# Weights of the second product: loaded, scaled, rounded and transposed in the second stage instead of the first

### Which function is being tuned?

```python
r_t = 0.9 * r_(t-1) + ctx_t * ctx_t          # scan over the batch rows of each 512 x 512 block
x   = x + layernorm(x) * r
y   = layernorm(x)
# FFN on quantized values; the scale of an activation is one maximum over the whole tensor
h   = relu(quant_linear(y, w1, b1))          # y: uint8 range, w1: int8 range per row, b1: integer units
x   = x + quant_linear(h, w2, b2)            # same for h, w2 and b2
```

### What does the change do?

The quarters of w1 are handled at every fourth batch of stage 1 (4, 8, 12, 16), where before a quarter of w1 or w2 came at every second. The quarters of w2 are loaded in stage 2 at the ends of batches 5 to 8, into two parked places that are free by then. Two batches later (pair 1 of batches 7 to 10) VectorE takes the row maxima, and GpSimd rounds the quarter straight into the place in w2T where its transpose will stand. At pair 6 of batches 8 to 11 TensorE transposes it into the two PSUM banks that also serve the transposes of x, and one copy on VectorE puts it back over itself. ScalarE has no part in it.

```diff
+W2_AT = 5
     def weights_at(j):
-        m = j // 2 - 1
-        return [m] if j % 2 == 0 and 0 <= m < len(quarters) else []
+        k = j // 4 - 1
+        return [k] if j % 4 == 0 and 0 <= k < NQ else []
...
+        w2_stage = [arena[:, (8 + n) * ROW:(9 + n) * ROW] for n in range(2)]
...
+        def w2_quarter(k):
+            return w2T[:, :, k * P:(k + 1) * P]
...
+            def load_w2(k):
+                if k < 2:
+                    sp.wait_ge(x_scaled, (w2_place[k] + 1) * NI)
+                    x2_is_stored(sp, parked[k + 1])
                 else:
+                    sp.wait_ge(w_int, NQ + k - 1)
+                sp.dma_start(w2_stage[k % 2], w2_rows[:, k, :]).then_inc(w_loaded[k % 2], 16)
...
+                if 0 <= b - W2_AT < NQ:
+                    load_w2(b - W2_AT)          # sync: after the stores of batch b
...
+            def round_w2(k):                     # gpsimd, after all of stage 1
+                gp.wait_ge(w_scale, NQ + k + 1)
+                gp.tensor_scalar(w2_quarter(k), w2_stage[k % 2].rearrange("p (a f) -> p a f", a=NF), isw[1][:, k:k + 1],
+                                 UNIT, ALU.mult, ALU.mult).then_inc(w_int, 1)
...
+            def keep_w2(k):                      # vector
+                dve.wait_ge(w_turned, 2 * NQ + k + 1)
+                dve.tensor_copy(w2_quarter(k), tp_banks.rearrange("p (a f) -> p a f", a=NF)).then_inc(w_kept, 1)
...
                     max_sums(b, q)
+                    if q == 1 and 0 <= b - W2_AT - 2 < NQ:
+                        weight_scales(1, b - W2_AT - 2)
+                    if q == 6 and 0 <= b - W2_AT - 3 < NQ:
+                        keep_w2(b - W2_AT - 3)
...
+            def turn_w2(k, b):                   # tensor
+                pe.wait_ge(w_int, NQ + k + 1)
+                pe.wait_ge(xq_kept, b + 2)
+                for n in range(NF):
+                    last = pe.transpose(tp_banks[:, n * P:(n + 1) * P], w2T[:, n, k * P:(k + 1) * P], ident_b[:, :])
+                last.then_inc(w_turned, 1)
...
                     if q == 2 and b + 1 < NB:
+                        if 0 <= b - 1 - W2_AT - 3 < NQ:
+                            pe.wait_ge(w_kept, 2 * NQ + b - 1 - W2_AT - 2)
                         turn_x(b + 1)
+                    if q == 6 and 0 <= b - W2_AT - 3 < NQ:
+                        turn_w2(b - W2_AT - 3, b)
                     hidden(b, q)
```

More of the change, by code:

```diff
@@ L85, in build @@
     y_group = {j: g for g, js in enumerate(y_groups) for j in js}
-    quarters = [(w, k) for w in range(2) for k in range(4)]
+    NQ = 4
     scans, tiles = [(0, 0)], []
@@ L203, in build @@
         w_ints = [arena[:, 7 * ROW + n * (ROW // 2):7 * ROW + (n + 1) * (ROW // 2)].bitcast(F16) for n in range(2)]
+        w2_stage = [arena[:, (8 + n) * ROW:(9 + n) * ROW] for n in range(2)]
+        w2_place = [order_b.index(parked[n + 1]) for n in range(2)]
+        assert [parked[n + 1] % XS for n in range(2)] == [0, 1]
         st1, st2 = (work[:, at:at + RING * NI * 6].rearrange("p (n e) -> p n e", e=6)
@@ L312, in quantized_from, with turned_w1 @@
             return xt[order_b[t] % XS] if t < XS else x2t[(t - XS) % NX]
-        def turned_weights(m, h):
-            w, k = quarters[m]
+        def turned_w1(k, h):
             bank = ps[:, 6 + h, :].bitcast(F16)
-            if w == 0:
-                return w1T[:, 2 * h:2 * h + 2, k * 4 * P:(k + 1) * 4 * P], bank.rearrange("p (a f) -> p a f", a=2)
-            return w2T[:, 8 * h:8 * h + 8, k * P:(k + 1) * P], bank.rearrange("p (a f) -> p a f", a=8)
+            return w1T[:, 2 * h:2 * h + 2, k * 4 * P:(k + 1) * 4 * P], bank.rearrange("p (a f) -> p a f", a=2)
+        def w2_quarter(k):
+            return w2T[:, :, k * P:(k + 1) * P]
         @block.sync
@@ L331, in load_x, with load_w1 @@
                 sp.dma_start(xt[j % XS], x_rows[j]).then_inc(x_loaded[j % XS], 16)
[L333 to L337, removed]
-                else:
-                    sp.dma_start(w_stage[m % 2], w2_rows[:, k, :]).then_inc(w_loaded[m % 2], 16)
+            def load_w1(k):
+                wait_count(sp, w_int, k - 1)
+                sp.dma_start(w_stage[k % 2].rearrange("p (c d) -> p c d", c=4), w1_rows[:, 4 * k:4 * k + 4, :]).then_inc(w_loaded[k % 2], 16)
+            def load_w2(k):
+                if k < 2:
+                    sp.wait_ge(x_scaled, (w2_place[k] + 1) * NI)
+                    x2_is_stored(sp, parked[k + 1])
+                else:
+                    sp.wait_ge(w_int, NQ + k - 1)
+                sp.dma_start(w2_stage[k % 2], w2_rows[:, k, :]).then_inc(w_loaded[k % 2], 16)
             def store_x2(b):
@@ L355, in _ @@
                 load_x(j + 1)
-            load_weights(0)
             sp.dma_start(brow[:, :], b1_rows).then_inc(b_loaded, 16)
@@ L364, in _ @@
                     load_x(j + LEAD)
-                for m in weights_at(j + 2):
-                    if m > 0:
-                        load_weights(m)
+                for k in weights_at(j + 2):
+                    load_w1(k)
                 if j + CS < NB:
@@ L481, in y_stats, with round_w1 @@
                 gp.tensor_tensor(rstd2[:, columns(js)], var, neg_half[:, 0:len(js) * NI], ALU.pow).then_inc(stats2_ready, 1)
[L483 to L490, removed]
+            def round_w1(k):
+                gp.wait_ge(w_scale, k + 1)
+                wait_count(gp, w_turned, 2 * (k - 1))
+                for c in range(4):
+                    part = slice(c * D, (c + 1) * D)
+                    last = gp.tensor_scalar(w_ints[k % 2][:, part], w_stage[k % 2][:, part], isw[0][:, k * 4 + c:k * 4 + c + 1],
                                             UNIT, ALU.mult, ALU.mult)
                 last.then_inc(w_int, 1)
+            def round_w2(k):
+                gp.wait_ge(w_scale, NQ + k + 1)
+                gp.tensor_scalar(w2_quarter(k), w2_stage[k % 2].rearrange("p (a f) -> p a f", a=NF), isw[1][:, k:k + 1],
+                                 UNIT, ALU.mult, ALU.mult).then_inc(w_int, 1)
             x_stats(x_group[0])
@@ L501, in _ @@
                     y_stats(y_group[j])
-                for m in weights_at(j):
-                    round_weights(m)
+                for k in weights_at(j):
+                    round_w1(k)
             y_stats(y_group[NB - 1])
+            for k in range(NQ):
+                round_w2(k)
         @block.scalar
@@ L523, in factors, with keep_w1 @@
                                scale=rstd1[:, u:u + 1]).then_inc(scan_scaled, 1)
-            def keep_weights(m):
-                act.wait_ge(w_turned, 2 * m + 1)
-                into, turned = turned_weights(m, 0)
+            def keep_w1(k):
+                act.wait_ge(w_turned, 2 * k + 1)
+                into, turned = turned_w1(k, 0)
                 act.activation(into, turned, ACT.Copy).then_inc(w_kept, 1)
@@ L548, in _ @@
                     square(j + 3)
-                for m in weights_at(j - 3):
-                    keep_weights(m)
+                for k in weights_at(j - 3):
+                    keep_w1(k)
                 if j == BIAS_AT + 1:
@@ L560, in keep_sums @@
                             x2_is_stored(act, done)
+                        act.wait_ge(w_int, 2 * NQ)
                     into = hheld[c - NLOAD]
@@ L647, in _, with weight_scales @@
                 link(dve.tensor_scalar(own_mat[:, (i - 1) * P:i * P], ident[:, :], DECAY ** -i, None, ALU.mult))
-            def weight_scales(m):
-                w, k = quarters[m]
+            def weight_scales(w, k):
                 rows = (4, 1)[w]
                 part = slice(k * rows, (k + 1) * rows)
-                dve.wait_ge(w_loaded[m % 2], 16 * (m // 2 + 1))
-                link(dve.tensor_reduce(wmax[w][:, part], w_stage[m % 2].rearrange("p (c d) -> p c d", c=rows), AX.X,
+                dve.wait_ge(w_loaded[k % 2], 16 * ((w * NQ + k) // 2 + 1))
+                link(dve.tensor_reduce(wmax[w][:, part], (w_stage, w2_stage)[w][k % 2].rearrange("p (c d) -> p c d", c=rows), AX.X,
                                        ALU.max, apply_absolute_value=True))
@@ L684, in y_stats, with keep_w1 @@
                     ins.then_inc(stats2_in, 1)
-            def keep_weights(m):
-                dve.wait_ge(w_turned, 2 * m + 2)
-                into, turned = turned_weights(m, 1)
+            def keep_w1(k):
+                dve.wait_ge(w_turned, 2 * k + 2)
+                into, turned = turned_w1(k, 1)
                 dve.tensor_copy(into, turned).then_inc(w_kept, 1)
@@ L708, in _ @@
                 if i == NI - 1:
[L709 to L712, removed]
+                    for k in weights_at(j):
+                        weight_scales(0, k)
+                    for k in weights_at(j - 3):
+                        keep_w1(k)
             y_stats(NU - 1)
-            for m in weights_at(NB - 1):
-                weight_scales(m)
             def over_partitions(col, spread):
@@ L760, in keep_xq @@
                 if b == 0:
-                    dve.wait_ge(w_int, 8)
```

(16 more changed lines are left out.)

### What does the profiler show before the change?

The page is one execution under the profiler, slowest core; times in us unless marked ns, Lnnn a source line. Parts: engine busy times, 40 slices in busy tenths (PEclk is TensorE's granted clock), DMA queues, the critical chain, the costliest instruction groups (busy, mean ns, idle before and its releaser), DMA issues.

```text
span 1228.8 us, 14782 instructions
## 1 busy us (share of the span) xinstructions
PE 1156.1 (94%) x5194; PEld 527.5 (43%) x5194; DVE 872.8 (71%) x1273; ACT 955.2 (78%) x1195; POOL 156.3 (13%) x400
## 2 busy tenths in 40 slices
PE   6798888895999999999999999799999999999998
PEld 2333333332444444444444444344444444444443
DVE  5999999995777777777777777565566555655565
ACT  5788889894777777777777776788788888888784
POOL 3466465552000000000000000000000000000000
PEclk9888899997999999999999999899999999999999
DMA  9999999931776999999999978789999999999996
GB/s 387 399 421 409 393 396 382 422 141 69 318 292 279 381 423 375 361 361 358 363 353 354 354 321 342 279 348 416 423 424 423 424 423 425 424 422 424 423 424 250
DMA packets 63570, 448.72 MB, mean 365 GB/s; under 512 B 6900, under 2 KB 6920, under 8 KB 9480
## 3 DMA queue, kind: packets, MB, share of 16 engines
q1 hardware_dynamic: 51976, 363.89, 72.0%
q10 hardware_dynamic: 11520, 83.89, 18.7%
HBM read 254.81 MB, written 192.94 MB: 364 GB/s over the span
## 4 chain that ended last, share of the span: by engine, by line
PE 78%; DVE 10%; DMA 5%; ACT 4%; issue 2%; POOL 1%; SPq 0%; POOLq 0%; DVEq 0%; ACTq 0%
PE ps L903 36%; PE ps L945 36%; DMA xq<-in_ctx_dram 4%; DVE work L666 3%; DVE work L682 2%; PE ps L925 2%; PE ps L875 2%; DVE xq L676 2%; ACT xq L522 1%; PE ps L867 1%; DVE wmax L654 1%; DVE work L676 1%; ACT xq L511 1%; DMA xq<-in_x_dram 1%; ACT xq L519 0%
## 5 line engine op out<-in xcount | busy, mean ns | idle before, releaser
L903 PE MATMUL ps<-xq,w1T 128*128 128x512 f16 x2048 | 449.7, 380 | 1.4 <-DVE xq L765 1.4
L945 PE MATMUL ps<-w2T,xq 128*128 128x512 f16 x2048 | 445.7, 381 | 2.3 <-ACT xq L623 2.0
L756 DVE TENSOR_REDUCE work<-xq 128x2 f32<-128x1024 f32 x255 | 311.1, 1220 | 126.8 <-ACT xq L567 126.8
L623 ACT ACTIVATE xq<-xq,hb,hs 128x512 f16<-128x512 f32 x446 | 321.0, 800 | 68.5 <-PE ps L945 59.4
L567 ACT ACTIVATE xq<-ps 128x1024 f32<-128x1024 f32 x255 | 261.1, 1024 | 124.0 <-PE ps L903 123.8
L945 PEld LDWEIGHTS ps<-w2T,xq 128*128 128x128 f16 x2048 | 200.9, 98 | 247.1 <-ACT xq L623 4.5
L903 PEld LDWEIGHTS ps<-xq,w1T 128*128 128x128 f16 x2048 | 199.6, 98 | 237.6 <-issue 3.3
L804 DVE TENSOR_TENSOR work<-ps,cs_bc 128x512 f32<-128x512 f32 x128 | 88.4, 691 | 183.0 <-PE ps L945 176.3
L867 PE MATMUL ps<-xq,work 128*128 128x512 f32 x256 | 144.6, 652 | 34.6 <-ACT xq L511 34.4
L875 PE MATMUL ps<-xq,work 128*128 128x512 f32 x192 | 108.8, 650 | 13.5 <-ACT xq L522 13.3
L522 ACT ACTIVATE xq<-ps,ones,cs_bc 128x512 f32<-128x512 f32 x128 | 99.0, 773 | 14.5 <-PE ps L875 13.1
(11 more groups left out here) (110 smaller groups left out, 516.1 us busy)
## 6 DMA issues: line engine op xcount, KB each, us to landing
hidden_scratch<-xq SPq DMA_DIRECT2D x120, 1024.0 KB, 6.8
xq<-hidden_scratch SPq DMA_DIRECT2D x104, 1024.0 KB, 26.6
work<-x_scratch ACTq DMA_DIRECT2D x42, 1024.0 KB, 10.3
xq<-in_ctx_dram SPq DMA_DIRECT2D x32, 1024.0 KB, 9.2
xq<-in_x_dram SPq DMA_DIRECT2D x24, 1024.0 KB, 9.8
x_scratch<-xq SPq DMA_DIRECT2D x24, 1024.0 KB, 7.9
out_dram<-work ACTq DMA_DIRECT2D x24, 1024.0 KB, 9.0
w1T<-hidden_scratch SPq DMA_DIRECT2D x16, 1024.0 KB, 27.1
```

The lines of the kernel that those rows point to most:

```text
L623: act.activation(hq[c % HQ], src[:, c % 2, :], ACT.Relu, bias=hb[:, q:q + 1], scale=hs[:, q:q + 1]).then_inc(h_scaled, 1)
L756: dve.tensor_reduce(hmax[:, b * NF + 2 * q:b * NF + 2 * q + 2], src, AX.X, ALU.max).then_inc(kept_maxed, 1)
L903: last = pe.matmul(bank, w1T[:, k, f * P:(f + 1) * P], xq_rows(b, k), start=(k == 0), stop=(k == KD - 1))
L945: last = pe.matmul(acc_bank(s, i), src[:, i * P:(i + 1) * P], w2T[:, q, :], start=first, stop=final)
```

### How long did it take before?

| what | value |
|---|---|
| median of 3 runs | 1229.23 us |
| profiled execution: its own time / its span | 1231.06 / 1228.8 us |
| granted TensorE clock, mean | 0.972 |
| TensorE / VectorE / ScalarE / GpSimd busy | 94% / 71% / 78% / 13% |
| mean DMA rate | 365 GB/s |

### What did the forecast say?

The prediction took VectorE and DMA together to bound stage 1, and TensorE to be always busy in stage 2. Its sum was 1229.2 - 11 + 3.6 + 0.5 = 1222.3 us, with a range of 1216 to 1228.

### Did it help?

The kernel needs nearly the same time, 0.35% less.

The kernel after the change takes 1225.97 us (median of 10 runs, 1222.07 to 1228.07), the kernel before 1229.76 us on the same chips (10 runs, 1227.25 to 1233.61). The ratio is 0.9965, with a 95% interval of 0.9956 to 0.9975: faster by 0.35%, some 4.3 us (the medians differ by 3.8), where 7 were forecast. The time lies inside the stated range, in its slower half.

A forecast was written before the change was run, and what follows sets the result against it.

The forecast's parts named there:

- What bounded stage 1: In stage 1, VectorE (busy 59.45 of 60 us from 180 to 240 us) and DMA (0.99) hold it at once.
- The size of stage 1's gain: In stage 1, VectorE loses 13.5 us and DMA 10.4 us; the smaller limits the gain, taken as 11 us.
- The term of 10.4 us: In stage 1, DMA loses 4.2 MB, at about 405 GB/s 10.4 us.
- Stage 2's transposes: In stage 2, 64 transposes on the path that sets its end; sixteen take 0.89 us, so 3.6 us added.
- Maxima and copies on VectorE in stage 2: In stage 2, they fall into VectorE's idle quarter; no time was charged for them.
- The backlog of DMA: In stage 2, four more MB make some 7 us of backlog; most should fit, so 0.5 us is charged.
- The rival outcome: Stage 2: backlog outlasts the store ring, stalls about 8 us; stage 1 gives back 5; 1236 us; slower chance 0.08.

### Why the direction was right and the forecast gain too large

The measured outcome, 0.35% faster, is the sum of three things. Moving w2 out of stage 1 was worth some 12 to 13 us there. The new spacing of w1, which came along with it, put a quarter of w1 right ahead of ctx loads and took back about 5 us: with only that order turned round the kernel took 1221.24 us, where the change alone took 1225.97. Stage 2 grew by about 3 us, by the transposes of w2.

**What bounded stage 1.** The prediction said that VectorE and DMA hold it at once. That there are two nearly equal limits held, and was shown: with w2's maxima and copies on VectorE nearly left out alone the kernel was 2.5 us faster, with its loads cut to a sixteenth alone 1.6 us, with both 8.6 us (interval 6 to 11). Neither cut is worth much while the other limit stands. But the limit beside VectorE is not DMA's bytes: with the same bytes and the same work, and the ctx loads issued ahead of those of x and w1, the kernel was about 5.8 us faster than the change alone. By the chains it is the loop of the ctx loads, which go round four places: place free, load issued, landed, squared, scanned. The prediction also read the stretch from 180 to 240 us as free of weights; two of w2's copies on VectorE still fall in it, at 187.3 and 202.4 us, 1.3 us in all, which changes little.

**The size of stage 1's gain.** This step missed. The prediction meant to take the smaller of the two removed amounts, 13.5 us of VectorE and 10.4 us of DMA, and wrote 11 us, which is neither. The profiles show 7.0 us: the first product starts at 288.5 us instead of 295.5. The sum treated the other half of the diff, the quarters of w1 at every fourth batch instead of every second, as if it moved nothing. But ctx goes round four places, and in the trace the long waits come at every fourth batch; now a quarter of w1 was issued 1.1 to 1.5 us ahead of exactly that load, three times out of four. The ctx load took 12 to 13 us instead of 9, and ScalarE waited 3.1 to 4.3 us. Two runs show that it costs about 5 us. With only the w1 load moved behind the ctx load, the kernel was 1221.24 us, 0.9928 of before. With only the spacing put back to every second batch it was 1220.34 us, 0.9924 of before; that is 9.4 us gained where the full change had 4.3. There the first product starts at 282.5 us, 13.0 us ahead of the kernel before. By the profiles a quarter in the second half of stage 1 cost 3.2 us of the stage in the kernel before, so that four were worth 12.8 us; it cost 5.2 us after the change and 2.4 us once issued behind the ctx load. That the order of issue costs this is shown. That the spacing does it, by meeting the same place of the ring each time, is argued: the run with the old spacing also had all quarters loaded by about 90 us. Nor is the path of the loss traced through the engines, for ScalarE's waits for ctx add up to 17.4 us with w1 behind and to 15.9 us with it ahead (60 to 240 us).

The Trainium skill says in "DMA: Bandwidth & Descriptors" (Queues, rings and completion order) that on each DMA engine the descriptors are consumed in ring order. The traces fit this: a ctx load with 1 MB issued just ahead of it took 12.4 and 12.8 us, and its like with that 1 MB behind it 9.1 and 8.8 us; 1 MB at 400 GB/s takes 2.6 us.

**DMA's bytes.** The term of 10.4 us came from 4.2 MB over a rate of about 405 GB/s, taken as fixed. It isn't. A share of 1.00 went with 397 GB/s after the change and a share of 1.01 with 417 GB/s once the ctx load was issued first, from 60 to 240 us, with the same bytes in all. With VectorE's part of w2 nearly left out of the kernel before, the rate there rose from 403 to 416 GB/s (in its fastest run), with the same bytes and the same order. So the rate followed the pace of the stage, and a DMA share of 1.0 did not mean that the engines could do no more. That is also why the gain with the old spacing, 13.0 us, could pass 10.4 us: the rate rose from 403 to 408 GB/s, which over some 250 us of loads is worth about 3 us (an estimate).

**Stage 2's transposes.** Forecast 3.6 us, from sixteen at 0.89 us. The trace shows 0.89 us for each quarter. The stage as a whole grew by 2.7 us; the rest is the clock at its start. The first sixteen products took 6.06 us before and 5.22 us after: the granted clock was 0.50 (1.2 GHz) over the first 2.5 us of both, and over the rest of them 0.64 before and 0.86 after, so it rose to 1.00 (2.4 GHz) sooner. From run to run of these kernels the sixteen took 5.2 to 6.6 us. Without these sixteen the stage, from the first start to the last start of the first product, is 465.9 us long in all four profiles with w2 in stage 1 and 469.4 to 469.5 us in all four with w2 in stage 2: about 3.5 us more, as forecast.

**Maxima and copies on VectorE in stage 2.** They were to fit into its idle quarter, and did: from 400 to 440 us it is busy for 35.73 of 40 us, where it was 29.62 before, and TensorE for 40.00 in both.

**The backlog of DMA.** Forecast: some 7 us behind, nearly all inside the ring of stores, 0.5 us charged. The stores of the sums landed after 12.5 us instead of 7.6 (median, 380 to 500 us), still under the 18 us that the ring gives them (ten pairs of about 1.8 us), and TensorE was busy for all 420 us from 320 to 740 us. With the transposes accounting for the whole growth of the stage, the term should have been zero. The rival outcome had two halves: stalls of 8 us, which did not come, and a stage 1 that gives back only 5 us, to which the 7.0 us came close, though by the order of loads.

**The total.** The forecast was 1222.3 us. With the measured terms, by the two profiles: 1228.8 (span before) - 7.0 + 2.7 - 0.5 (from the last first product to the end) = 1224.0 us, the span after.

That the total came within 4 us of the forecast is in part luck: the sum left out the 5 us that the new spacing cost, and against that it set w2's removal 1 to 2 us too low and stage 2 1.4 us too high (4.1 forecast, 2.7 in the profiles, 0.8 of the difference by the clock). What stays open: whether the loads of x ahead of ctx cost anything of their own (0.9918 with them behind too, 0.9928 without, intervals that overlap), whether a period other than four would have avoided the loss with the same quarters in the same part of the stage, and what the kernel before would gain from the ctx load first; neither of the last two was tried.

### What carries over to other kernels?

When a stream of buffers goes round a ring of n places, look at what is issued ahead of each of its loads in the same queue. Be wary of extra transfers with a period of n, which can meet the same late place every time (argued here, not shown apart). Issue the load that is wanted soonest, and whose place came free last, first; bulk that is not urgent goes behind it. Where two resources both look full, price a cut by removing both, since either alone can show almost nothing (2.5 and 1.6 us here, 8.6 together), and don't read a DMA share of 1.0 as a fixed rate.

### What did the runs show of the hardware?

The DMA engines at a share of 1.00 to 1.01 moved 397 or 417 GB/s over the same 180 us of stage 1, with the same 1 MB transfers, by the order of issue alone. In stage 2 they moved 424 GB/s from 440 to 480 us with TensorE busy for all 40.00 us of it. Sixteen float16 transposes of 128x128 in a stream of products cost TensorE 0.89 us at a granted clock of 1.00.
